# Output projection with its oT_hi products first and its oT_lo products last, and reciprocals one masking nearer to their exponentials

## The diff under test

In the output projection, TensorE first takes the eight products whose stationary operand is oT_hi, as soon as oT_hi is ready, and then, after a wait for oT_lo, the four with oT_lo. On VectorE, the reciprocal of head 0 stands ahead of the masking of head 2 and that of head 1 ahead of the masking of head 3. A wait for all four maskings of the step is added ahead of TensorE's first transposes of prob, which write the banks that the masking reads.

```diff
                 if not last:
                     keys(n, 1 - u)
+                inverse(0)
                 masked(2)
-                inverse(0)
+                inverse(1)
                 masked(3)
-                inverse(1)
                 inverse(2)
                 inverse(3)
...
-            def project_out(w):
+            def project_out_hi(w):
                 for h in range(QH):
-                    ins = mm3(ps[:, 7, :], both((oTh, oTl), cut(h)), both(wo[w], h), h == 0, h == QH - 1)
+                    for k in range(2):
+                        pe.matmul(ps[:, 7, :], oTh[:, cut(h)], wo[w][k][:, h], start=h == 0 and k == 0, stop=False)
+
+            def project_out_lo(w):
+                for h in range(QH):
+                    ins = pe.matmul(ps[:, 7, :], oTl[:, cut(h)], wo[w][0][:, h], start=False, stop=h == QH - 1)
                 ins.then_inc(s_wo, 1)
...
+                pe.wait_ge(s_s, n * QH)
                 for k in range(min(len(chunks), 4)):
                     turn(k)
 
-                pe.wait_ge(s_otl, n)
+                wo_set = 1 - w if is_row(b, 0) and not is_step(g, 0) else w
+                pe.wait_ge(s_oth, n)
                 pe.wait_ge(s_acc, n)
                 pe.wait_ge(s_wol, g * QH + QH)
-                project_out(1 - w if is_row(b, 0) and not is_step(g, 0) else w)
+                project_out_hi(wo_set)
+                pe.wait_ge(s_otl, n)
+                project_out_lo(wo_set)
```

More of the change, by code:

```diff
@@ L1627, in _ @@
                     pe.wait_ge(s_acc, G * B + 1)
-                    project_out(1)
+                    project_out_hi(1)
+                    project_out_lo(1)
 def laid_out(i):
```

## The computation

```python
q, k = rope(rmsnorm(x @ Wq.T)), rope(rmsnorm(x @ Wk.T))      # 32 query heads, 8 kv heads, D = 128
k_all, v_all = concat(k_cache[block_table], k), concat(v_cache[block_table], v)   # 512 + 128 keys
scores = where(valid, q @ k_all.T * D ** -0.5, -1e30)
o = softmax(scores) @ v_all
x = x + o.reshape(B, S, 32 * D) @ Wo.T
```

## Baseline

| | |
|---|---|
| median of 3 runs | 1340.95 us (1340.09 to 1341.07) |
| the profiled execution's own time | 1342.77 us |
| its span | 1341.1 us |
| TensorE matmul busy | 1315.8 us (98%) |
| VectorE busy | 997.1 us (74%) |
| GpSimd busy | 913.4 us (68%) |
| ScalarE busy | 772.3 us (58%) |
| mean granted TensorE clock | 0.996 |

### Its profile

One profiled execution on the slowest core, in us unless ns is written; L12 is line 12 of the kernel. 1 busy time (PEld: TensorE's weight loads), 2 busy tenths in 40 slices (PEclk: granted clock), 3 DMA queues, 4 the chain that ended last, 5 costly groups with the idle time before them and its releaser, 6 DMA issues.

```text
span 1341.1 us, 23874 instructions
## 1 busy us (share of the span) xinstructions
PE 1315.8 (98%) x7240; PEld 1139.3 (85%) x7240; DVE 997.1 (74%) x2232; ACT 772.3 (58%) x1561; POOL 913.4 (68%) x1097
## 2 busy tenths in 40 slices
PE   8999999989999999999999999999999999999998
PEld 6888877868888888888888888888888888888886
DVE  4544431767888888888788878888888888887876
ACT  4644310356675666666656666666666666665564
POOL 0333143568887778877877887788778777877762
PEclk9899999999999999999999999999999999999999
DMA  8665675335566555655565556556565655554545
GB/s 196 219 223 204 212 252 177 102 117 160 166 167 175 152 151 152 195 160 156 155 186 163 152 161 168 167 162 168 168 164 153 183 146 164 153 148 142 145 158 188
DMA packets 266216, 225.62 MB, mean 168 GB/s; under 512 B 149254, under 2 KB 226183, under 8 KB 262919
## 3 DMA queue, kind: packets, MB, share of 16 engines
q1 hardware_dynamic: 262024, 190.91, 49.8%
q0 software_dynamic: 4096, 33.56, 7.3%
HBM read 185.07 MB, written 72.89 MB: 192 GB/s over the span
## 4 chain that ended last, share of the span: by engine, by line
PE 85%; DVE 7%; issue 3%; DMA 2%; POOL 2%; ACT 2%; SPq 1%; DVEq 0%; POOLq 0%; ACTq 0%
PE ps L1308 25%; PE ps L1310 25%; PE ps L1309 25%; PE ps L1584 5%; PE ps L1494 2%; POOL prob L688 1%; DVE prob_turned L1192 1%; PE ps L1330 1%; ACT prob L909 1%; DVE prob L1234 1%; DVE w_lo L962 1%; DMA prob_rows<-prob_turned 1%; PE ps L1500 0%; DMA pT_lo<-prob_rows 0%; PE ps L1407 0%
## 5 line engine op out<-in xcount | busy, mean ns | idle before, releaser
L1234 DVE CUSTOM_DVE_ANT_0 prob<-ps,row_mask,neg_scale 128x640 f32<-128x640 f32 x256 | 223.7, 882 | 57.6 <-PE ps L1310 51.8
L909 ACT ACTIVATE prob<-prob,neg_max 128x640 f32<-128x640 f32 x256 | 212.4, 830 | 74.3 <-DVE neg_max L1234 74.0
L688 POOL TENSOR_SCALAR prob<-prob,row_inv 128x640 f32<-128x640 f32 x256 | 202.7, 806 | 41.5 <-DVE row_inv L1242 37.9
L655 POOL TENSOR_TENSOR pT_lo<-pT_lo,pT_hi 128x1024 fp32r<-128x1024 f32 x63 | 152.2, 2416 | 80.3 <-ACT pT_hi L709 80.3
L592 POOL DMA_DIRECT2D kv_rows<-in_kv x128 | 62.7, 490 | 153.1 <-issue 108.4
L1308 PE MATMUL ps<-kT_hi,qT_hi 128*128 128x320 f32 x512 | 159.0, 311 | 2.8 <-DVE kT_lo L962 2.1
L1309 PE MATMUL ps<-kT_lo,qT_hi 128*128 128x320 f32 x512 | 158.2, 309 | 0.0
L1310 PE MATMUL ps<-kT_hi,qT_lo 128*128 128x320 f32 x512 | 157.9, 308 | 0.0
L1308 PE MATMUL ps<-pT_hi,v_hi 128*128 128x512 f32 x320 | 131.9, 412 | 0.0
L709 ACT ACTIVATE qT_hi<-ps 128x512 fp32r<-128x512 f32 x64 | 38.4, 600 | 159.0 <-PE ps L1494 159.0
L1310 PE MATMUL ps<-pT_hi,v_lo 128*128 128x512 f32 x320 | 126.5, 395 | 0.0
(11 more groups left out here) (248 smaller groups left out, 3779.4 us busy)
## 6 DMA issues: line engine op xcount, KB each, us to landing
kv_rows<-in_kv POOLq DMA_DIRECT2D x128, 256.0 KB, 4.5
prob_rows<-prob_turned SPq DMA_DIRECT2D x63, 512.0 KB, 2.6
pT_lo<-prob_rows SPq DMA_DIRECT2D x252, 128.0 KB, 2.8
k_in<-kv_rows SPq DMA_DIRECT2D x256, 64.0 KB, 3.1
v_in<-kv_rows SPq DMA_DIRECT2D x64, 256.0 KB, 3.6
wq_in<-in_wq SPq DMA_DIRECT2D x32, 384.0 KB, 4.3
row_mask<-mask_rows SPq DMA_DIRECT2D x64, 160.0 KB, 3.7
w_in<-in_w SPq DMA_DIRECT2D x9, 1024.0 KB, 6.1
```

The source lines that it names most:

```text
L655: gp.tensor_tensor(late(pTl), f32(late(pTl)), f32(late(pTh)), ALU.subtract).then_inc(s_ll, 1)
L688: gp.tensor_scalar(prob[:, h, :], prob[:, h, :], row_inv[:, h:h + 1], 1.0, ALU.mult, ALU.mult).then_inc(s_pn, 1)
L909: act.activation(prob[:, h, :], prob[:, h, :], ACT.Exp, bias=neg_max[:, h:h + 1], scale=-1.0, accum_out=row_sum[:, h:h + 1]).then_inc(s_e, 1)
L1234: dve.tensor_tensor_reduce(out=prob[:, h, :].rearrange("p (k n) -> p k n", k=2), in0=ps[:, bank:bank + 2, 0:KHALF], in1=row_mask[u][:].rea ...
```

## A guess before measuring

The prediction took TensorE to bound the attention steps. Savings of 0.5 us (last step), 0.7 (first) and 0.25 for each of four other stalls made 2.2: 1340.95 - 2.2 = 1338.75, given as 1338.8 us, range 1336.8 to 1341.2.

## Measured

The kernel needs nearly the same time, 0.48% more.

| | before | after |
|---|---|---|
| median, us | 1340.62 (6 runs, 1338.29 to 1341.07) | 1347.21 (6 runs, 1345.87 to 1348.72) |
| the profiled execution's own time, us | 1342.77 | 1346.94 |
| its span, us | 1341.1 | 1345.3 |

The ratio is 1.0048, with an interval of 1.0038 to 1.0058: the changed kernel is 6.6 us slower. (Between the two profiled executions the difference is smaller, 4.2 us.) The prediction was 1338.8, in a range of 1336.8 to 1341.2.

A forecast was written before the change was run, and what follows sets the result against it.

The forecast's parts named there:

- TensorE bounds the attention steps: In a 200 us stretch of the attention steps, TensorE was said to be busy for all 200.00 us.
- nothing that only lets another engine finish sooner is worth anything there: In the attention steps, an earlier finish on an engine other than TensorE was counted as gaining nothing.
- the scaling on GpSimd starts a little earlier: Scaling of prob starts earlier, but TensorE reaches the transposes of prob later than that anyway in nearly every step.
- oT_hi first turns most of each wait for oT_lo into a wait for q_rot: First step's output projection: the 0.71 us wait for oT_lo ends, but all except 0.28 us becomes a q_rot wait.
- the 0.28 that were forecast: Gain kept in the first step: q_rot ready at 297.80, against the queries' turning that started at 298.08.
- The ceiling of 5.0 us: Most that could be won over the whole run: TensorE's waits, 2.9 us for oT_lo and 2.1 for scaled prob.
- The estimated gain of the earlier reciprocals: Last step: some 0.5 us returned; first step: earlier scaling moves the chain forward by up to one masking's length.
- The prediction's way to a slower kernel: Waits before the transposes and mid-projection cost TensorE about 0.05 us in each of 64 steps: 3.2 us, ending about 1342.

## Looking back

### Why the prediction was wrong

The changed kernel took 1347.21 us against 1340.62, 6.6 us more, where 2.2 us less had been forecast. The main cause is the earlier reciprocals: they let GpSimd finish the scaling of prob sooner (0.38 us in the median step) and begin its next instruction, kT_lo (the subtraction that makes the lo part of the turned keys, 1.3 us), just ahead of VectorE's k_sum (the sum of the two rope terms of the next key), which then had to wait for all of it. In 25 of 63 steps k_sum took over 1 us in place of the 0.28 us that it needs alone, the lo part of the attended output (oT_lo) and the rotated queries (q_rot) came later by the same chain on VectorE, and TensorE, which has no slack, waited. From the first product of the projection to the first turn of a query it took 3.15 us in the median of those 25 steps, where 2.84 is usual: 9.2 us more in all 25, the first step among them. Part of that came back, as TensorE stood 7.3 us less ahead of the projection (77.5 us against 84.8 in 63 steps). Holding kT_lo back until k_sum was done gave 1339.67 us; moving one operand of k_sum to PSUM, with every order and wait left as changed, gave 1339.27 us.

Point by point:

- That TensorE bounds the attention steps was right. It is busy for 199.15 of 200 us in the middle stretch even in the slower kernel.
- The step that failed is "nothing that only lets another engine finish sooner is worth anything there", together with "the scaling on GpSimd starts a little earlier". It was taken to mean that an earlier finish off the path also costs nothing, and the sum has no term for it. The runs showed that it moves the next instruction of that engine too, here kT_lo, against another engine's work. The profile before held the warning: k_sum had a median of 542 ns and a minimum of 279 for the same 128 x 128 sum, and in each of the 63 steps it ended 0.13 to 0.14 us behind the end of one of GpSimd's scalings. It was waiting for GpSimd already, for the tail of one instruction; in the 25 steps the change made it wait for the next one.
- The Trainium skill, page SBUF — State Buffer, section "Who interferes with whom", says that a VectorE instruction with two SBUF inputs contends with a GpSimd instruction that reads SBUF, and that issue order decides who blocks. The traces agree: 1.42 us behind kT_lo with two operands in SBUF, 0.28 us behind kT_lo with one of them in PSUM. On the order they agree in 62 of the 63 steps of the changed kernel: in 24 kT_lo started first and k_sum was held, in 38 k_sum started first and was not held by kT_lo. In the remaining step k_sum started first and was held all the same.
- That oT_hi first turns most of each wait for oT_lo into a wait for q_rot was right: with the projection's order alone TensorE waited 2.6 us in five places for q_rot and none for oT_lo, where it had waited 2.9 us in five for oT_lo. That kernel took 1339.24 us, 1.2 less than before on the same chip, which its interval (0.9982 to 1.0001) does not tell from nothing. In its trace, TensorE's time from the first turn of prob to the end of turning the queries fell by 3.8 us over 63 steps, 1.8 of them in the first step. There the 0.71 us for oT_lo became 0.58 us for q_rot, so this wait gave 0.13 us and not the 0.28 that were forecast.
- The ceiling of 5.0 us was low. In ten steps of the kernel before, the segment from the first turn of prob to the first product exceeded its median of 1.23 us, by 7.5 us together. This had no part in the miss.
- The estimated gain of the earlier reciprocals, 0.5 us in the last step and more in the first, did not show in the time: with k_sum freed, 1339.67 and 1339.27 us stand beside 1339.24 without them. In the last step TensorE waited 0.9 us for the scaled prob in both kernels with the old reciprocals and 0.6 us in all four with the earlier ones: 0.3 us, where 0.5 was estimated. The other 1.2 us of this wait, in the first step, is gone in the kernel with the projection's order alone too, and is there again with k_sum from PSUM, so it can't be put down to the reciprocals.
- The prediction's way to a slower kernel, that the two added waits cost TensorE 0.05 us in each step, does not hold. The kernel with k_sum from PSUM has both waits and takes 1339.27 us. In an undisturbed step, the segment from the first product of the projection to the first turn of a query takes 2.84 us with the wait in its middle and 2.86 without.
- The two halves of the change interact. The reciprocals alone cost 12.3 us (1352.68 against 1340.42), because TensorE then waits for the late oT_lo ahead of all twelve products, 7.9 us in 31 places by the profile. With the eight oT_hi products first, the kernel loses 6.6 us.

What remains open: which steps are hit. GpSimd's kT_lo and VectorE's k_sum start within 0.14 us of each other in 43 of the 63 steps of the changed kernel, and steps of the same code fall on both sides; no run here shows what decides it in each.

### What to carry to other kernels

When a change lets an engine off the critical path run earlier, list the instruction that it will start next and what the other engines do at that moment. For VectorE and GpSimd, look at the spread of each VectorE instruction that has two operands in SBUF. Here a minimum of 279 ns beside a median of 542 meant that k_sum (the sum of two rope terms) was already waiting inside its own busy time, where no view of waits lists it, and a shift of 0.4 us took it to over 1 us in 25 steps. The cure may be one operand in PSUM or one wait that lets the short instruction go ahead of the long one; each of them took the whole loss away here.

### What the runs showed of the hardware

- A VectorE instruction held up by GpSimd shows as busy, not as idle. VectorE's busy time rose from 997.1 to 1008.2 us with the same instructions, and fell to 977.8 us when k_sum, the sum of two rope terms, read one operand from PSUM. All executions of k_sum together took 36.8, 52.7 and 17.8 us in these three. So even before the change, 19.0 us of VectorE's busy time (36.8 - 17.8) were waits of this kind.
- Between two GpSimd instructions in a row the waiting k_sum mostly goes ahead, but not always. Before the change it started ahead of GpSimd's kT_lo subtraction in every step and ended 0.13 to 0.14 us after a scaling of prob, the last of the four in 54 steps and the third in 9. In the changed kernel's first step it began at 291.26, during the third scaling, and took 2.19 us, through the fourth and to the end of kT_lo.
- The other direction shows too: GpSimd's neg_scale of 128 x 4 elements (L647) takes 0.20 to 0.21 us in 63 of its 64 executions before, and about 0.99 us in 21 of them in the changed kernel. In one of these it starts 0.01 us behind VectorE's wq_lo, which has two operands in SBUF, and ends 0.05 us after it:

```profile
847.10 0.95 DVE L962 TENSOR_TENSOR wq_lo<-wq_in,wq_hi  x1
847.11 0.99 POOL L647 TENSOR_SCALAR neg_scale<-rstd 128x4 f32<-128x4 f32 x1 [0.17 <-POOL rstd L644]
```

Over the run the busy time of neg_scale rose from 13.8 to 29.5 us. It isn't what cost the time: with the reciprocals alone it stayed at 13.8 us, and that kernel was the slowest.

- VectorE's transposes of prob from SBUF to SBUF (two in 1.29 us) ran beside GpSimd's kT_lo subtraction without loss: 1.29 us when they overlapped it for 0.96 us, in the kernel with k_sum from PSUM, and 1.29 us behind its end, in the changed kernel. They read one operand in SBUF, k_sum two.
